# The experts' gate with the tokens as the moving side, and the second half's norm, turns and logits moved into the first half's gating

### Which function is being tuned?

```python
h = rmsnorm(x, ln2_w)
t = h.reshape(-1, d)                      # 2048 tokens x 256
logits = t @ gate_w.T                     # 16 experts
probs = jax.nn.softmax(logits, axis=-1)
topv, topi = jax.lax.top_k(probs, K)      # K = 6
topv = topv / jnp.sum(topv, axis=-1, keepdims=True)
cw = jnp.zeros((T, E), t.dtype).at[jnp.arange(T)[:, None], topi].add(topv)
g = jnp.einsum('td,eid->eti', t, eg_w)
u = jnp.einsum('td,eid->eti', t, eu_w)
hh = jax.nn.silu(g) * u
routed = jnp.einsum('eti,edi,te->td', hh, ed_w, cw)
```

### Which lines change?

The gate's weights (two parts of 16 columns, 32 in all) become the stationary side and 512 tokens at a time the moving side: four products for each group instead of sixteen. The result stands experts by tokens, so ScalarE copies it out and a product with a folding matrix (two identities on top of each other) turns it back to tokens by experts and adds the two parts. The second half's norm statistics, turns, high and low parts and logits move ahead of pass 0; its shift, choice and weighing are two steps earlier, and so are the turns and the store of its weights.

```diff
--- before.py
+++ after.py
@@ -745,7 +745,14 @@
     return done
 
 
-def norm_statistics(ve, n, half, src, eps, centred):
+def late_statistics(ve, n, src):
+
+    for t in range(EARLY, BATCHES):
+        last = ve.bn_stats(n.st[:, t], src[:, t])
+    n.link(ve, last)
+
+
+def norm_statistics(ve, n, half, src, eps, centred, measured=False):
 
     def link(instruction):
         n.link(ve, instruction)
@@ -753,10 +760,8 @@
     tiles = range(half * BATCHES // 2, (half + 1) * BATCHES // 2)
     c = slice(half * BATCHES // 2, (half + 1) * BATCHES // 2)
     va, rs, nt, nu, shift = (a[:, c] for a in (n.va, n.rs, n.nt, n.nu, n.shift))
-    if half == 1:
-        for t in range(EARLY, BATCHES):
-            last = ve.bn_stats(n.st[:, t], src[:, t])
-        link(last)
+    if half == 1 and not measured:
+        late_statistics(ve, n, src)
     for t in tiles:
         last = ve.bn_aggr(n.mv[:, t], n.st[:, t])
     link(last)
@@ -888,8 +893,10 @@
         bank = [ctx.enter_context(nc.psum_tensor(f"m_bank{i}", [P, GW], F32)) for i in range(8)]
         g_ps, u_ps, o_ps = bank[0:2], bank[2:4], bank[6:8]
         cwT_ps = (bank[4], bank[5], bank[4], bank[5])
-        logits_ps = (bank[6], bank[4])
-        nrm.banks = [(bank[0], bank[1]), (bank[2], bank[3]), (bank[4], bank[5]), (bank[4], bank[5])]
+
+        lgT_ps, logits_ps = (bank[6], bank[7], bank[6], bank[7]), bank[4]
+        lgT, fold = sb("lgT", [2 * EXPERTS, 2, GW]), sb("fold", [2 * EXPERTS, EXPERTS])
+        nrm.banks = [(bank[0], bank[1]), (bank[2], bank[3]), (bank[6], bank[7]), (bank[4], bank[5])]
 
         PAD = EXPERTS // 2
         HALF_TILES = BATCHES // 2
@@ -899,6 +906,7 @@
         gmx, cnt, need, tot, inv = (sb(n, [P, HALF_TILES]) for n in ("gmx", "cnt", "need", "tot", "inv"))
 
         x_plus = sem("x_plus")
+        folded, lgT_done, lgT_out = (sem(n) for n in ("folded", "lgT_done", "lgT_out"))
         logits_done, g_shift, g_exp, g_chain, cw_ready = (sem(n) for n in ("logits_done", "g_shift", "g_exp", "g_chain", "cw_ready"))
         cwT_done, cwT_out, cw_stored = sem("cwT_done"), sem("cwT_out"), [sem(f"cw_stored{g}") for g in range(GROUPS)]
         cw_in = [sem(f"cw_in{j}") for j in range(SLOTS)]
@@ -920,17 +928,17 @@
 
         def gate_clear(ve):
             ve.memset(cw[:, :, EXPERTS:CW_ROWS], 1.0)
+            ve.tensor_tensor(fold[:], e.ident[0:2 * EXPERTS, 0:EXPERTS], e.ident[0:2 * EXPERTS, EXPERTS:2 * EXPERTS],
+                             ALU.add).then_inc(folded, 1)
             ve.memset(pre[0][:], 0.0)
             link(ve, ve.memset(pre[1][:], 0.0))
 
         def gate_shift(ve, half):
 
-            lps = logits_ps[half][:, 0:HALF_TILES * 2 * EXPERTS].rearrange("p (t a e) -> p t a e", a=2, e=EXPERTS)
+            lps = logits_ps[:, 0:HALF_TILES * EXPERTS].rearrange("p (t e) -> p t e", e=EXPERTS)
             ve.wait_ge(logits_done, half + 1)
-            link(ve, ve.tensor_copy(lg[:], lps[:, :, 0]))
-            link(ve, ve.tensor_tensor(lg[:], lps[:, :, 1], lg[:], ALU.add))
-            link(ve, ve.tensor_reduce(gmx[:], lg[:], X_AXIS, ALU.max))
-            ve.tensor_tensor(lg[:], lg[:], spread(gmx[:]), ALU.subtract).then_inc(g_shift, 1)
+            link(ve, ve.tensor_reduce(gmx[:], lps, X_AXIS, ALU.max))
+            ve.tensor_tensor(lg[:], lps, spread(gmx[:]), ALU.subtract).then_inc(g_shift, 1)
 
         def gate_choose(ve, half):
 
@@ -960,20 +968,35 @@
             ve.tensor_tensor(cw[:, half * HALF_TILES:(half + 1) * HALF_TILES, 0:EXPERTS], sel[:], spread(inv[:]),
                              ALU.mult).then_inc(cw_ready, 1)
 
-        def pe_logits(pe, half):
+        def pe_logits(pe, g):
+
+            if g == 0:
+                pe.wait_ge(mw.gate_split, 2)
+            pe.wait_ge(nrm.lo_done, KT * (g + 1))
+            for k in range(KT):
+                for h in (hT_hi, hT_lo):
+                    mm = pe.matmul(lgT_ps[g][0:2 * EXPERTS, :], mw.gate_parts[:, k].rearrange("p a e -> p (a e)"),
+                                   h[:, k, g * GW:(g + 1) * GW], start=(k == 0 and h is hT_hi),
+                                   stop=(k == KT - 1 and h is hT_lo), skip_group_check=True)
+            mm.then_inc(lgT_done, 1)
+
+        def pe_turn_logits(pe, half):
 
             if half == 0:
-                pe.wait_ge(mw.gate_split, 2)
-            pe.wait_ge(nrm.lo_done, KT * 2 * (half + 1))
+                pe.wait_ge(folded, 1)
             for b in range(HALF_TILES):
-                t = half * HALF_TILES + b
-                out = logits_ps[half][:, b * 2 * EXPERTS:(b + 1) * 2 * EXPERTS]
-                for k in range(KT):
-                    for h in (hT_hi, hT_lo):
-                        mm = pe.matmul(out, h[:, k, t * P:(t + 1) * P], mw.gate_parts[:, k].rearrange("p a e -> p (a e)"),
-                                       start=(b == 0 and k == 0 and h is hT_hi), stop=(k == KT - 1 and h is hT_lo),
-                                       skip_group_check=True)
+                if b % GROUP == 0:
+                    pe.wait_ge(lgT_out, 2 * half + b // GROUP + 1)
+                c = (b % GROUP) * P
+                mm = pe.matmul(logits_ps[:, b * EXPERTS:(b + 1) * EXPERTS], lgT[:, b // GROUP, c:c + P], fold[:],
+                               start=(b == 0), stop=True, skip_group_check=True)
             mm.then_inc(logits_done, 1)
+
+        def act_logits(act, g):
+            act.wait_ge(lgT_done, g + 1)
+            if g >= 2:
+                act.wait_ge(logits_done, 1)
+            act.activation(lgT[:, g % 2], lgT_ps[g][0:2 * EXPERTS, :], ACT.Copy).then_inc(lgT_out, 1)
 
         def pe_turn_weights(pe, half):
 
@@ -1036,11 +1059,7 @@
                     pe_gate_up(pe, it, i)
                 if (before := lagging(it, i, first)) is not None:
                     pe_down(pe, *before)
-                if first and i in (1, 2):
-                    norm_tensor(pe, nrm, e.ident[:], i + 1)
-                if first and i == 3:
-                    pe_logits(pe, 1)
-                if first and i == 7:
+                if first and i == 5:
                     pe_turn_weights(pe, 1)
 
         def act_silu(act, it, i):
@@ -1055,16 +1074,15 @@
 
         def act_pass(act, it, first=False):
             for i in range(STEPS):
-                act_silu(act, it, i)
+                if not (first and i < 2):
+                    act_silu(act, it, i)
                 if i > 0:
                     act_hi(act, it, i - 1)
                 elif not first:
                     act_hi(act, it - 1, STEPS - 1)
-                if first and i in (1, 2):
-                    act_high(act, i + 1)
-                if first and i == 4:
+                if first and i == 2:
                     act_exp(act, 1)
-                if first and i == 8:
+                if first and i == 6:
                     act_weights(act, 1)
 
         def ve_add(ve, it, i):
@@ -1090,13 +1108,11 @@
                 if not (isinstance(it, int) and S < 2):
                     ve.wait_ge(in_lod, S - 1)
                 ve.tensor_tensor(inner[:, par], u_ps[par][:], gated[:, par], ALU.mult).then_inc(inner_done, 1)
-                if first and i in (1, 2):
-                    ve_low(ve, i + 1)
+                if first and i == 1:
+                    gate_shift(ve, 1)
+                if first and i == 2:
+                    gate_choose(ve, 1)
                 if first and i == 3:
-                    gate_shift(ve, 1)
-                if first and i == 4:
-                    gate_choose(ve, 1)
-                if first and i == 5:
                     gate_weigh(ve, 1)
                 before = lagging(it, i, first)
                 if before is not None and before[1] % SLOTS == SLOTS - 1:
@@ -1176,9 +1192,9 @@
                     sp.dma_start(raw[:, j], ins["w_moe"][:, SLOTS + j]).then_inc(raw_in[j], 16)
                 for it in range(PASSES):
                     for i in range(STEPS):
-                        if it == 0 and i in (0, 2 * SLOTS):
-                            sp_store(sp, 2 * i // (2 * SLOTS))
-                            sp_store(sp, 2 * i // (2 * SLOTS) + 1)
+                        if it == 0 and i in (0, 2 * SLOTS - 2):
+                            for g in ((0, 1) if i == 0 else (2, 3)):
+                                sp_store(sp, g)
                         sp_spread(sp, it, i)
                         if 1 <= it < PASSES - 1 and SLOTS <= i < 2 * SLOTS:
                             sp_refill(sp, it + 1, i - SLOTS)
@@ -1195,10 +1211,18 @@
             def _(act):
                 act_high(act, 0)
                 act_high(act, 1)
+                act_logits(act, 0)
+                act_logits(act, 1)
                 act_exp(act, 0)
-                act_weights(act, 0)
                 for g in (2, 3):
                     norm_scalar(act, nrm, g, e.Y, False)
+                for i in range(2):
+                    act_silu(act, 0, i)
+                act_high(act, 2)
+                act_weights(act, 0)
```

(19 more changed lines are left out.)

### What does the profiler show before the change?

The page is one execution under the profiler, slowest core; times in us unless marked ns, Lnnn a source line. Parts: engine busy times, 40 slices in busy tenths (PEclk is TensorE's granted clock), DMA queues, the critical chain, the costliest instruction groups (busy, mean ns, idle before and its releaser), DMA issues. The chain is left out here.

```text
span 1613.4 us, 25780 instructions
## 1 busy us (share of the span) xinstructions
PE 1484.7 (92%) x9484; PEld 1319.1 (82%) x9484; DVE 856.8 (53%) x1647; ACT 650.1 (40%) x1880; POOL 638.8 (40%) x498
## 2 busy tenths in 40 slices
PE   4399999999999986999999999968999999969997
PEld 4379999989999975888888888855898999858886
DVE  4733343434345765534334344456666667678885
ACT  2244544444444543322222222224455555544442
POOL 4123431231244530365454636332544444225553
PEclk9789999999999997999999999979999999989998
DMA  6020210000000003123231312141000000000000
GB/s 215 0 102 1 79 52 3 1 28 27 1 1 1 1 1 102 34 81 111 63 113 59 114 59 65 52 135 52 1 2 1 1 0 1 2 1 11 13 14 17
DMA packets 29974, 65.19 MB, mean 40 GB/s; under 512 B 4852, under 2 KB 11316, under 8 KB 28216
## 3 DMA queue, kind: packets, MB, share of 16 engines
q1 hardware_dynamic: 29032, 61.15, 11.7%
q10 hardware_dynamic: 848, 2.76, 0.5%
HBM read 61.66 MB, written 2.24 MB: 40 GB/s over the span
## 5 line engine op out<-in xcount | busy, mean ns | idle before, releaser
L1112 POOL TENSOR_TENSOR in_lo<-inner,in_hi 128x512 fp32r<-128x512 f32 x100 | 129.3, 1293 | 247.7 <-ACT in_hi L1054 247.7
L1087 DVE TENSOR_TENSOR gated<-m_bank,spread_cw 128x512 f32<-128x512 f32 x100 | 69.1, 691 | 216.8 <-ACT m_bank L1049 216.8
L1049 ACT ACTIVATE m_bank<-m_bank 128x512 f32<-128x512 f32 x100 | 58.1, 582 | 298.9 <-PE m_bank L829 298.8
L616 POOL TENSOR_TENSOR b_prob<-b_prob,b_rec 128x512 f32<-128x512 f32 x64 | 66.7, 1042 | 251.9 <-DVE b_rec L581 251.9
L827 PE MATMUL m_bank<-m_hT_hi,m_hi 128*128 128x512 f32 x400 | 160.9, 402 | 2.3 <-DVE gated L1087 2.3
L829 PE MATMUL m_bank<-m_hT_hi,m_lo 128*128 128x512 f32 x400 | 160.2, 401 | 0.0
L828 PE MATMUL m_bank<-m_hT_lo,m_hi 128*128 128x512 f32 x400 | 160.2, 400 | 0.0
L522 ACT ACTIVATE b_prob<-b_prob,b_nmax 128x128 f32<-128x128 f32 x256 | 99.3, 389 | 89.2 <-DVE b_nmax L575 89.2
L1659 ACT ACTIVATE t_prob<-t_bank,t_nmax 128x128 f32<-128x128 f32 x256 | 90.5, 369 | 90.7 <-DVE t_nmax L1733 90.7
L827 PE MATMUL b_ring<-hT_hi,w_hi 128*128 128x512 f32 x256 | 107.7, 421 | 5.3 <-DVE ao_lo L550 2.8
L827 PE MATMUL m_bank<-m_hi,in_hi 128*128 128x256 f32 x400 | 112.4, 281 | 0.0
(11 more groups left out here) (314 smaller groups left out, 4392.7 us busy)
## 6 DMA issues: line engine op xcount, KB each, us to landing
spread_cw<-cw_rows SPq DMA_DIRECT2D x104, 128.0 KB, 2.9
m_raw<-in_w_moe SPq DMA_DIRECT2D x20, 384.0 KB, 3.7
w_raw<-in_w_attn SPq DMA_DIRECT2D x6, 1024.0 KB, 5.0
spread_cw<-cw_rows SPq DMA_DIRECT2D x16, 224.0 KB, 2.9
fw_raw<-in_w_ffn SPq DMA_DIRECT2D x1, 3072.0 KB, 10.1
spread_cw<-cw_rows SPq DMA_DIRECT2D x16, 192.0 KB, 2.8
spread_cw<-cw_rows SPq DMA_DIRECT2D x16, 160.0 KB, 2.8
X<-in_x SPq DMA_DIRECT2D x4, 512.0 KB, 12.1
```

What stands on the lines that cost most here:

```text
L616: pool.tensor_tensor(prob[:, h], prob[:, h], over_groups(rec[:, j % 2, h]), ALU.mult).then_inc(norm_done, 1)
L1049: act.activation(g_ps[i % 2][:], g_ps[i % 2][:], ACT.Silu).then_inc(silu_done, 1)
L1087: ve.tensor_tensor(gated[:, par], g_ps[par][:], spread_cw[:, j], ALU.mult).then_inc(gated_done, 1)
L1112: pool.tensor_tensor(in_lo[:, i % RING], inner[:, i % 2], in_hi[:, i % RING].bitcast(F32), ALU.subtract).then_inc(in_lod, 1)
```

### How long did it take before?

| what | value |
|---|---|
| median of 3 runs | 1614.22 us (1611.99 to 1614.25) |
| the profiled execution | 1615.21 us, span 1613.4 us |
| granted TensorE clock, mean | 0.963 of full |
| TensorE busy | 1484.7 us, 92% |
| VectorE busy | 856.8 us, 53% |
| ScalarE busy | 650.1 us, 40% |
| GpSimd busy | 638.8 us, 40% |

### What happened to the run time?

Faster: a run takes 0.53% less time than it did.

The changed kernel takes 1604.53 us (median of 6, 1600.82 to 1605.77) against 1613.11 us for the kernel before in the same runs: ratio 0.9947, 95% interval 0.993 to 0.9964, 8.6 us faster. The profiled execution took 1604.93 us, its span is 1603.0 us.

The account below looks back on a forecast made before the run. From 638.63 us TensorE's remaining work and its start set the end; before that it waits for the experts' weights. 3.5 + 0.8 + 1.7 + 1.0 = 7.0 us faster, giving 1607.2 us, range 1604.0 to 1611.0.

Parts of the forecast that it names:

- restart sooner: Wait before pass 0: store of the gate's weights about 1 us sooner, hence TensorE's restart about 1 us sooner; 1.0 us.
- turns out of the pass: First pass's busy stretch: the turns of the second half's last group, 645.49 to 646.28, leave it; 0.8 us.
- logits out of the pass: First pass's busy stretch: the second half's logits, 650.57 to 654.06, leave it; 3.5 us.
- lower clock behind the logits: Six microseconds behind the second half's narrow products: granted clock 0.72 becomes near full without them; about 1.7 us.
- Work taken out of the stretch where TensorE is the bound: From TensorE's restart at 638.63 on: second half's logits and last group's turns leave, 3.5 and 0.8 us.
- The spread takes its 8.4 us as before: Between store and first weighting (629.47 to 637.89): the spread from memory keeps its 8.4 us.
- a chain ahead of the restart that outlasts the transfer of the weights: Before the restart: new serial chain outlasts the spread by over 8 us, restart at 648, about 1618 us; slower: 0.03.

### Why was the prediction right, and which terms were mis-sized?

The forecast was 7.0 us faster, as a sum of four terms: 3.5 us of the second half's logits and 0.8 us of its turns out of the busy part of the first pass, 1.7 us of lower clock behind those logits, and a restart of TensorE 1.0 us sooner. Measured were 8.6 us. The main cause of the outcome: ahead of the pass TensorE waits for the gate's weights, and the change does the second half's norm turns and logits in that wait while it makes the wait itself shorter. 4.3 us of work left the busy stretch, TensorE restarted 2.7 us sooner, and 2.7 us that the lower clock had cost fell away. At the eleventh weighting the change is 9.9 us ahead of the kernel before (63.58 us instead of 73.48 from the phase's first turn), at the end of the experts' phase 8.7 (446.17 instead of 454.89), and the whole kernel 8.6. That the total came so near the forecast is in part luck: the stage won 2.9 us more than forecast, and 1.2 of that was lost behind it to slower steps, which come and go between executions.

| term | forecast, us | measured in the stage, us |
|---|---|---|
| restart sooner | 1.0 | 2.7 (25.26 instead of 27.97 from the phase's first turn) |
| lower clock at the restart | none | 1.1 (twelve products in 4.21 instead of 5.29) |
| turns out of the pass | 0.8 | 0.8 |
| logits out of the pass | 3.5 | 3.5 |
| lower clock behind the logits | 1.7 | 1.6 (twelve products in 2.80 instead of 4.42) |
| sum | 7.0 | 9.7 of 9.9 |

**Work taken out of the stretch where TensorE is the bound: right.** The forecast counted 4.3 us of turns and logits in full. The pass has no gap (in the change, TensorE was busy in all of the 18.4 us from 641.6 to 660.0), so each microsecond taken out of it does count in full. The other way round, 15 wide products (3.5 us of TensorE's time) added to the changed kernel's pass cost 3.5 us at the eleventh weighting.

**The clock behind the narrow products: right, and shown by itself.** The forecast held that without the second half's narrow logits the granted clock behind them, 0.72 over six microseconds, would be near full. The 32 products of 32 columns, put back into the changed kernel, took 3.5 us and cost 5.0; 15 wide ones of the same 3.5 us cost 3.5. Behind the narrow ones the granted clock was 0.60 over 4 us, between its two levels of 1.2 and 2.4 GHz, behind the wide ones 1.00, although TensorE stood still in neither case. The size is not fixed: in the kernel with nothing changed but ScalarE's first two SiLU moved ahead, the clock fell while the same narrow products still ran, and the lower level cost 3.2 us, where in the kernel before it cost 1.6. Nor do all narrow products do it: in the kernel with only the orientation changed, sixteen folding turns of 16 columns took 1.9 us in the pass, and the clock stayed at 1.00 behind them. The 32-column products follow each other every 0.11 us at the upper level, the 512-column ones every 0.233 us: a sixteenth of the columns takes half of the time, not a sixteenth. In front of each stands a load of 128 columns of weights. The Trainium skill, "TensorE: Matmul & The Clock Gate", section "LDWEIGHTS (loading the stationary operand)", puts such a load at its columns divided by 1.2 in nanoseconds, an estimate of 107 ns for 128 columns; the 112 ns from one narrow product to the next are near it, while the rows of the loads themselves last 0.19 us each and overlap one another.

**"The spread takes its 8.4 us as before": wrong, and that was the mis-sized term.** The forecast put the restart 1 us sooner because the store would be 1 us sooner and the transfer behind it would take as long. The store was 0.9 us sooner as forecast (628.57 instead of 629.47). But before, the weights had landed at 636.4 (the second transfer was issued at 633.1 and landed 3.3 us later), and the first weighting waited until 637.89 for ScalarE, which had to do the second half's norm and a table load before its SiLU. ScalarE's rows in the kernel before:

```profile
632.59 3.30 ACT L809 ACTIVATE m_xn<-Y,m_rs 128x256 f32<-128x256 f32 x8 [2.67 <-DVE m_rs L63]
635.91 1.28 ACT L1049 ACT_TABLE_LOAD   x1
637.20 1.07 ACT L1049 ACTIVATE m_bank<-m_bank 128x512 f32<-128x512 f32 x2
```

The row of the first weighting said so too: its idle time was ended by ScalarE's result, not by a transfer. With nothing changed but ScalarE's first two SiLU, moved ahead of those copies, the way from store to first weighting fell from 8.42 to 6.85 us and was ended by the transfer; in the change it is 6.68. The change orders ScalarE in the same way, so 1.6 to 1.7 us of its sooner restart comes from there. All nine profiles agree: with the SiLU early the way took 6.55 to 6.85 us and was ended by the transfer, with the SiLU late it took 7.73 to 8.42 us and was ended by ScalarE. The table load took 1.28 us; the Trainium skill, "ScalarE: Activation LUTs", section "What ACT_TABLE_LOAD costs", gives about 1283 ns, and the trace agrees.

**The clock at the restart: left out, and its cause stays open.** Before, the twelve products behind the restart all ran at the lower level (0.50 over 5.3 us); in the change the lower level ends after 2.9 us. That is worth 1.1 us. The forecast had no term for it, though the trace of the kernel before showed the lower clock there. In the change TensorE works at the second half's logits and their folding turns up to 0.6 us before the restart (635.39 and 635.99), and in four profiles of kernels with this order the twelve products took 4.2 to 4.3 us. That this work is the reason is not shown: with the orientation alone, and only eight turns in the wait as before, they took 4.5 us in one profile and 5.3 in the other. So up to 0.8 us of such a gain comes and goes between executions of one kernel.

**1.2 us of the stage's 9.9 was given back by the end of the phase.** That is not work: the steps of the later passes took 4.218 us in this profile and 4.205 in that of the kernel before, and 89 steps of 0.013 make 1.2. The kernel with the orientation alone showed 4.218 in one profile and 4.205 in another, and the change with 15 wide products added showed 4.205, so it belongs to the execution and not to the change.

**Neither half of the change does it alone.** With the orientation alone the restart was 3.4 us sooner and the stage 5.5 us shorter in one profile and 4.7 in another: the second half's turns, products and folding turns still stood in the pass (0.8 + 1.9 + 1.9 us), but without the fall of the clock. With the move alone the restart was 4.7 us later, since the 32 narrow products took 5.7 us (at 0.61) and outlasted the spread, and only 1.3 us were left. Together the gain in the stage is 9.9, more than the sum of 5.5 and 1.3: wide products fit into the wait, narrow ones don't. The forecast named one way to a slower kernel, a chain ahead of the restart that outlasts the transfer of the weights. It is real; it was met with the old orientation (restart at 32.6 us from the phase's first turn, where the change has 25.3) and not with the new one, whose last folding turn ended at 635.4 when the weights landed at 635.2.

What stays open: by medians taken side by side the orientation alone gave 0.9964 (0.9951 to 0.9976) and the whole change 0.9949 (0.9933 to 0.9964), 2.4 us apart where their phases are 4.1 to 4.4 us apart. An earlier set of runs had the orientation alone at 0.9942, 8.8 us by the medians where its phase had gained 4.3; all three kernels of that set lay 4.0 to 4.5 us lower by their medians than their phases say, so a median against the kernel before carries more than these microseconds. The profiles order the two kernels; the medians of the whole do not settle by how much.

### What carries over to other kernels?

Read what ended a wait before pricing it: a weighting that waits for a transfer and for an activation is bounded by the later of the two, and the row names it. By the rows of the kernel before, an earlier store alone could not have moved the first weighting, since ScalarE's result came after the weights (no run tried it). If work is to be put into an engine's wait, first make it fit: with few output columns, put the many tokens on the moving side, so that the small operand is what is loaded. A stream of products with few moving columns can cost more than its own time: here the granted clock fell behind 32 of them although TensorE never stood still.

### What was not expected of the hardware?

A stream of 32-column products with no gap lowered the granted clock (to 0.60 over the next 4 us), while 512-column products of equal length left it at 1.00. The steps of the experts' passes took either 4.205 us or 4.218 us throughout an execution, in nine profiles of seven kernels (four times the longer, five times the shorter); one kernel showed both. Over 89 steps that is 1.2 us. The lower clock at TensorE's restart also differs between executions of one kernel: twelve products took 4.5 us in one and 5.3 in the other.
